# Local attention with its projections as three fp32r products, and a longer software pipeline

### What does this kernel compute?

```python
def _layer(x, wqkv, qs, ksc, wo, lg, lb, w1, b1, w2, b2):
    h = shift_token(x)               # second half of the channels from the token before
    q, k, v = jnp.split(h @ wqkv, 3, axis=-1)
    q, k, v = (to_heads(q), to_heads(k), to_heads(v))
    q = l2norm(q) * qs
    k = l2norm(k) * ksc
    q, k = rotary_xpos(q, k)         # q*cos*scale + rotate_half(q)*sin*scale
    o = local_attention(q, k, v)     # softmax over the own and the former window
    x = x + o @ wo
    ...
```

### What does the change do?

In `local_attention` x, the weights of q, k and v and the swapped weights are split into an fp32r part (ScalarE) and the rest (VectorE, GpSimd for v), and each product of `project`, `rotate` and `project_v` becomes three fp32r matmuls. The sums of squares stay in float32. The weights and x are split in pieces, the later ones inside the first three steps. Norms are now taken two steps after the projection, scores three, mix four, the output five; scores go first in TensorE's step, and `copy_out` moves from ScalarE to VectorE. The output projection comes one step later in each sequence, and the whole runs N+6 steps in place of N+5. To make room the experts' weights no longer hold a region from the start: they are loaded at the start of stage M and of stage C, each in a block of its own.

```diff
-    last = N + 5
+    last = N + 6
 
 
     def v_piece(t):
         return t % pairs if t < N and t % pairs < 2 else None
 
     def finished(t):
-        return t // pairs - 2 if t % pairs == 0 and 0 <= t // pairs - 2 < SEQS else None
+        return t // pairs - 2 if t % pairs == 1 and 0 <= t // pairs - 2 < SEQS else None
 
     uses = {}
     for t in range(last):
-        if 0 <= t - 4 < N:
-            uses["out", t - 4] = len(uses) + 1
+        if 0 <= t - 5 < N:
+            uses["out", t - 5] = len(uses) + 1
         if v_piece(t) is not None:
             uses["v", t // pairs, v_piece(t)] = len(uses) + 1
         if finished(t) is not None:
             uses["add", finished(t)] = len(uses) + 1
 
...
     with ExitStack() as ctx:
-        xs = net.sbuf("l_x", [P, SEQS, LEN], ctx=ctx)
-        swapped = net.sbuf("l_swapped", [P, 2 * inner], ctx=ctx)
+        x_high = net.sbuf("l_xh", [P, SEQS, LEN], F32R, ctx=ctx)
+        x_rest = net.sbuf("l_xr", [P, SEQS, LEN], F32R, ctx=ctx)
+        w_high = net.sbuf("l_wh", [P, 5 * inner], F32R, ctx=ctx)
+        w_rest = net.sbuf("l_wr", [P, 5 * inner], F32R, ctx=ctx)
         cos = net.sbuf("l_cos", [P, 2, LEN], ctx=ctx)
         sin = net.sbuf("l_sin", [P, 2, LEN], ctx=ctx)
         sq = net.sbuf("l_sq", [P, 2, 2 * LEN], ctx=ctx)
         straight = net.sbuf("l_straight", [P, 2, 2 * LEN], ctx=ctx)
-        turned_by = net.sbuf("l_turnedby", [P, 2, 2 * LEN], ctx=ctx)
+        turned_by = net.sbuf("l_turnedby", [P, 3, 2 * LEN], ctx=ctx)
         size = net.sbuf("l_size", [P, 2, 2 * LEN], ctx=ctx)
...
+        def swapped_part(w, at, c, b):
+            halves = w[:, at * inner:(at + 2) * inner].rearrange("p (n h b d) -> p n h b d", n=2, b=2, d=dim // 2)
+            return halves[:, :, 2 * c:2 * c + 2, b, :]
+
         with nc.Block(no_gpsimd_drain=True) as block:
             @block.tensor
             def _(pe):
                 def side(key):
                     if uses[key] > 1:
                         pe.wait_ge(s.side_read, uses[key] - 1)
+
+                def three(out, w, wr, m, mr):
+                    pe.matmul(out, w, m, start=True, stop=False)
+                    pe.matmul(out, w, mr, start=False, stop=False)
+                    return pe.matmul(out, wr, m, start=False, stop=True)
...
                 def project(u):
                     r, c = u // pairs, u % pairs
                     if c == 0:
-                        pe.wait_ge(s.x_ready, r // 2 + 1)
-                        pe.wait_ge(s.shifted, r // 2 + 1)
+                        pe.wait_ge(s.x_rest, r // 2 + 1)
+                    if r == 0:
+                        pe.wait_ge(s.w_rest, 3 * c + 1)
                     if u >= 1:
                         pe.wait_ge(s.cos_ready, u)
                     for n in range(2):
-                        done = pe.matmul(proj_ps[:, n, :], weights[:, n * inner + c * P:n * inner + (c + 1) * P],
-                                         xs[:, r, :], start=True, stop=True)
+                        of = slice(n * inner + c * P, n * inner + (c + 1) * P)
+                        done = three(proj_ps[:, n, :], w_high[:, of], w_rest[:, of], x_high[:, r, :], x_rest[:, r, :])
                     done.then_inc(s.proj_ready, 1)
 
                 def rotate(u):
                     r, c = u // pairs, u % pairs
-                    if u == 0:
-                        pe.wait_ge(s.weights_ready, 2)
-                    else:
+                    if r == 0:
+                        pe.wait_ge(s.w_rest, 3 * c + 3)
+                    if u >= 1:
                         pe.wait_ge(s.sin_ready, u)
                     for n in range(2):
-                        done = pe.matmul(rot_ps[:, n, :], swapped[:, n * inner + c * P:n * inner + (c + 1) * P],
-                                         xs[:, r, :], start=True, stop=True)
+                        of = slice((3 + n) * inner + c * P, (3 + n) * inner + (c + 1) * P)
+                        done = three(rot_ps[:, n, :], w_high[:, of], w_rest[:, of], x_high[:, r, :], x_rest[:, r, :])
                     done.then_inc(s.rot_ready, 1)
 
                 def mix(u):
...
-                    pe.matmul(side_ps[:, :], xs[:, r, n * P:(n + 1) * P], weights[:, 2 * inner:3 * inner],
-                              start=True, stop=True).then_inc(s.side_ready, 1)
+                    if r == n == 0:
+                        pe.wait_ge(s.v_rest, 1)
+                    of, v = slice(n * P, (n + 1) * P), slice(2 * inner, 3 * inner)
+                    three(side_ps[:, :], x_high[:, r, of], x_rest[:, r, of], w_high[:, v], w_rest[:, v])\
+                        .then_inc(s.side_ready, 1)
 
                 def project_out(r):
                     pe.wait_ge(s.side_read, uses["out", pairs * r + pairs - 1])
@@ -1218,19 +1236,19 @@
                     done.then_inc(s.side_ready, 1)
 
                 for t in range(last):
+                    if 0 <= t - 3 < N:
+                        scores(t - 3)
                     if 0 <= t - 1 < N:
                         sum_squares(t - 1)
-                    if 0 <= t - 2 < N:
-                        scores(t - 2)
-                    if 0 <= t - 3 < N:
-                        turn(t - 3)
                     if 0 <= t - 4 < N:
-                        turn_out(t - 4)
+                        turn(t - 4)
+                    if 0 <= t - 5 < N:
+                        turn_out(t - 5)
                     if t < N:
                         project(t)
                         rotate(t)
-                    if 0 <= t - 3 < N:
-                        mix(t - 3)
+                    if 0 <= t - 4 < N:
+                        mix(t - 4)
                     if v_piece(t) is not None:
                         project_v(t // pairs, v_piece(t))
                     if finished(t) is not None:
...
-                def shift(m):
-                    for r in (2 * m, 2 * m + 1):
-                        done = act.activation(xs[64:P, r, 1:LEN], x[64:P, r * LEN:(r + 1) * LEN - 1], ACT.Copy)
-                    done.then_inc(s.shifted, 1)
-
-                def swap():
-                    of = weights[:, 0:2 * inner].rearrange("p (h b d) -> p h b d", b=2, d=dim // 2)
-                    to = swapped[:, :].rearrange("p (h b d) -> p h b d", b=2, d=dim // 2)
+                def split_x(m):
+                    two = slice(2 * m, 2 * m + 2)
+                    of = x[:, 2 * m * LEN:2 * (m + 1) * LEN].rearrange("p (r t) -> p r t", r=2)
+                    act.activation(x_high[0:64, two, :], of[0:64, :, :], ACT.Copy)
+                    act.activation(x_high[64:P, two, 1:LEN], of[64:P, :, 0:LEN - 1], ACT.Copy)
+                    act.activation(x_high[64:P, two, 0:1], of[64:P, :, 0:1], ACT.Copy, scale=0.0).then_inc(s.x_high, 1)
+
+                def split_w(c):
+                    act.activation(straight_part(w_high, c), straight_part(weights, c), ACT.Copy).then_inc(s.w_high, 1)
                     for b in range(2):
-                        act.activation(to[:, :, b, :], of[:, :, 1 - b, :], ACT.Copy).then_inc(s.weights_ready, 1)
+                        act.activation(swapped_part(w_high, 3, c, b), swapped_part(weights, 0, c, 1 - b), ACT.Copy)\
+                           .then_inc(s.w_high, 1)
+
+                def split_v():
+                    act.activation(w_high[:, 2 * inner:3 * inner], weights[:, 2 * inner:3 * inner], ACT.Copy)\
+                       .then_inc(s.v_high, 1)
 
                 def norms(u):
                     act.wait_ge(s.clamped, u + 1)
@@ -1263,13 +1287,6 @@
                     if u >= 2:
                         act.wait_ge(s.mixed, u - 1)
                     act.activation(turned[:, u % 2, :, :], tp[:, :, :], ACT.Copy).then_inc(s.turned_read, 1)
-
-                def copy_out(u):
-                    r, c = u // pairs, u % pairs
-                    act.wait_ge(s.side_ready, uses["out", u])
-                    if c == 0 and r >= 2:
-                        act.wait_ge(s.side_ready, uses["add", r - 2])
...
@@ -1296,21 +1313,23 @@
                                    side_ps[:, :].rearrange("p (h d) -> p h d", d=dim), ACT.Copy)\
                        .then_inc(s.side_read, 1)
 
-                shift(0)
-                swap()
-                for m in range(1, SEQS // 2):
-                    shift(m)
+                split_x(0)
+                split_w(0)
+                split_v()
+                split_w(1)
                 for t in range(last):
-                    if 0 <= t - 1 < N:
-                        norms(t - 1)
-                    if 0 <= t - 3 < N:
-                        copy_turned(t - 3)
+                    if 0 <= t - 2 < N:
+                        norms(t - 2)
                     if 0 <= t - 4 < N:
-                        copy_out(t - 4)
+                        copy_turned(t - 4)
                     if t < N:
                         squares(t)
-                    if 0 <= t - 2 < N:
-                        exponentials(t - 2)
```

(145 more changed lines are left out.)

### Where does the old version spend its time?

One profiled execution on the slowest core, in us unless ns is written; L12 is line 12 of the kernel. 1 busy time (PEld: TensorE's weight loads), 2 busy tenths in 40 slices (PEclk: granted clock), 3 DMA queues, 4 the chain that ended last, 5 costly groups with the idle time before them and its releaser, 6 DMA issues. The chain is left out here.

```text
span 3198.1 us, 51318 instructions
## 1 busy us (share of the span) xinstructions
PE 2735.7 (86%) x18016; PEld 1899.9 (59%) x18016; DVE 1961.8 (61%) x3487; ACT 1610.2 (50%) x3670; POOL 1107.7 (35%) x881
## 2 busy tenths in 40 slices
PE   7988997998577766999898799889599899995998
PEld 4755664665233334888566466568377577774776
DVE  4644554654577775666555465467566477776564
ACT  4456565665434444555565565545355433232554
POOL 1222222322145433777222322235077400000576
PEclk9999998999798888999999899899699999997999
DMA  4000000000000000000100000000144000000442
GB/s 208 2 1 1 1 1 1 1 1 1 0 0 0 0 0 28 31 36 14 63 1 2 0 2 2 1 1 2 37 124 119 14 1 1 1 1 1 120 122 64
DMA packets 9987, 80.56 MB, mean 25 GB/s; under 512 B 1640, under 2 KB 1640, under 8 KB 2280
## 3 DMA queue, kind: packets, MB, share of 16 engines
q1 hardware_dynamic: 9744, 77.39, 7.6%
HBM read 76.01 MB, written 1.38 MB: 24 GB/s over the span
## 5 line engine op out<-in xcount | busy, mean ns | idle before, releaser
L366 POOL TENSOR_TENSOR e_hr<-e_hidden,e_hh 128x512 fp32r<-128x512 f32 x392 | 505.9, 1293 | 274.5 <-ACT e_hh L328 273.9
L1322 POOL TENSOR_TENSOR l_turnedby<-l_turnedby,l_straight 128x512 f32<-128x512 f32 x128 | 200.4, 1566 | 563.9 <-DVE l_turnedby L1369 563.9
L384 DVE TENSOR_TENSOR e_acted<-e_gate,spread 128x512 f32<-128x512 f32 x304 | 210.3, 692 | 189.4 <-ACT e_gate L344 179.6
L832 ACT ACTIVATE t_probs<-t_sc,t_negmax 65x256 f32<-65x256 f32 (+2 forms) x384 | 164.7, 437 | 318.0 <-DVE t_negmax L931 317.0
L344 ACT ACTIVATE e_gate<-e_gate 128x512 f32<-128x512 f32 x304 | 176.9, 582 | 272.0 <-PE e_gate L282 272.0
L393 DVE TENSOR_TENSOR e_hidden<-e_acted,e_up 128x512 f32<-128x512 f32 x328 | 225.6, 688 | 72.7 <-PE e_up L282 35.7
L358 POOL TENSOR_TENSOR e_wr<-w_experts,e_wh 128x384 fp32r<-128x384 f32 (+1 forms) x66 | 80.4, 1218 | 540.1 <-ACT e_wh L322 540.1
L328 ACT ACTIVATE e_hh<-e_hidden 128x512 fp32r<-128x512 f32 x392 | 244.8, 625 | 11.4 <-DVE e_hidden L393 6.8
L1362 DVE TENSOR_TENSOR l_straight<-l_proj,l_cos 128x512 f32<-128x512 f32 x128 | 88.6, 692 | 241.8 <-ACT l_sq L1278 241.8
L1832 POOL TENSOR_TENSOR m_hc<-m_state,m_c 128x1024 f32<-128x1024 f32 x64 | 151.4, 2367 | 242.5 <-DVE m_state L1899 186.7
L1257 ACT ACTIVATE l_size<-l_size 128x512 f32<-128x512 f32 x128 | 81.1, 633 | 263.2 <-DVE l_size L1350 263.2
(11 more groups left out here) (276 smaller groups left out, 6792.1 us busy)
## 6 DMA issues: line engine op xcount, KB each, us to landing
spread<-share_dram SPq DMA_DIRECT2D x24, 1024.0 KB, 4.7
spread<-share_dram SPq DMA_DIRECT2D x8, 896.0 KB, 5.4
w_experts<-w_e_dram SPq DMA_DIRECT2D x1, 6144.0 KB, 36.5
spread<-share_dram SPq DMA_DIRECT2D x8, 768.0 KB, 5.6
spread<-share_dram SPq DMA_DIRECT2D x8, 640.0 KB, 6.2
w_experts<-w_h_dram SPq DMA_DIRECT2D x1, 4800.0 KB, 14.2
spread<-share_dram SPq DMA_DIRECT2D x8, 512.0 KB, 6.3
w_f<-w_f_dram SPq DMA_DIRECT2D x1, 3213.0 KB, 16.0
```

Of the source, the lines that this page charges most:

```text
L366: pool.tensor_tensor(hid_rest[:, n % 3, :], hidden[:, n % 2, :], hid_high[:, n % 3, :].bitcast(F32), ALU.subtract).then_inc(s.hidden_rest, 1)
L384: dve.tensor_tensor(acted[:, n % 2, :], gate_ps[:, n % 2, :], cut(spread[:, i % 2, :], g), ALU.mult).then_inc(s.weighted, 1)
L832: last = act.activation(probs[0:rows, h % 3, at:at + w], sc[0:rows, h % 2, at:at + w], ACT.Exp, bias=neg_max[0:rows, h, n:n + 1], accum_ou ...
L1322: pool.tensor_tensor(turned_by[:, u % 2, :], turned_by[:, u % 2, :], straight[:, u % 2, :], ALU.add)\
```

### What were the times without the change?

| | |
|---|---|
| time, median of 3 runs | 3198.65 us (3196.22 to 3198.87) |
| the profiled execution | 3199.84 us; span 3198.1 us |
| busy in the span | PE 2735.7 us (86%), DVE 1961.8 (61%), ACT 1610.2 (50%), POOL 1107.7 (35%) |
| local attention, 300 to 440 us | 22 steps, so 6.36 us each; granted clock 0.98 in the stretch from 268 to 460 us |
| starts of four steps in a row (first matmul of the squares) | 322.24, 328.17, 333.14, 338.69 us, and then 347.9 us after the step with the output projection |
| float32 128x512 on VectorE, ScalarE, GpSimd | 0.69, 0.60, 1.57 us |

### What happened to the run time?

New time over old: 0.995, so faster.

The changed kernel takes 3182.51 us (median of 5 runs, 3178.65 to 3185.57) against 3198.65 for the kernel before (5 runs in the same session): ratio 0.995, 95% interval 0.9936 to 0.9965. That is faster, by 16 us where 45 were forecast.

What follows compares the result with a forecast made beforehand. TensorE was taken as nearly gapless in local attention, waiting for q and k and for copied values. Saving 64 us there, less 20 for splitting and the extra step, nets about 45: 3152 us, range 3105 to 3182.

Steps and rivals of the forecast that it cites:

- The new ring: Steady local-attention steps: the chain from scores through squares, projection, squaring and exponentials ends last, 5.2 us, not TensorE's work.
- What bounded the kernel before: Steady local attention: TensorE nearly gapless, waiting for q and k (14.9 us in 22 steps) and copied values (7.9 us).
- The step that failed: Local attention's four calls: four steps fall from 25.7 to 23.7 us, giving 64 us over 32 sequences.
- The count: Local attention's four calls: the saving per four steps applies over 32 sequences, 128 steps in all.
- The size: Four steps from 25.7 to 23.7 us: without output projection 5.2 to 5.4 each, with it 9.2 to about 7.8.
- The ends: Splitting at the start and the extra step at the end of each local-attention call: about 5 us lost, 20 in all.
- The late loads of the experts' weights: Loads before the experts: should be hidden behind the scan and the attention in front of them.
- The other side: Local attention: VectorE, taking over the output copy, becomes the ring at some 6.5 us a step: 3235 us; slower given 0.06.

### Why the prediction had the direction right and the gain wrong

**Main cause.** 45 us were forecast and 16 came, because the splitting that the fp32r products need takes back nearly all that they save; what is left is what the longer lags bring without them. The longer lags alone, with the float32 products kept, took 3182.14 us against 3182.51 for the whole change. The three fp32r products on top of them shorten the steady part of the four calls by 33 us (682.2 to 648.9), and the splitting takes 29 of it back: 22 us in the first four steps of the calls (66.7 to 89.0), 5 before them and 2 in the drain, the emptying of the pipeline. The 4 us that are left in these traces do not show in the medians. So the direction is owed to the lags, and not, as forecast, to the lags and the products together. With the splits inside the first three steps left out (later products use the first pieces again) the kernel took 3158.31 us in one run, 24 less.

**The new ring: right.** It was forecast that steps would end on a chain through scores, squares, transposes, projection, squaring and exponentials, 5.2 us. The steps without values take 5.26. With the sums of squares moved behind the projections, same work, they take 4.68 and the kernel 3144.85 us.

**What bounded the kernel before: half right.** It was put down to a nearly gapless TensorE that waits for q and k. In the steps without values the bound was a ring of VectorE and ScalarE with no matmul in it, 5.73 us here (timelines of VectorE and ScalarE in the kernel before, in order of time):

```profile
333.83 0.68 DVE L1377 TENSOR_TENSOR l_qk<-l_turnedby,l_size 128x512 f32<-128x512 f32 x1
...
334.98 0.68 DVE L1350 TENSOR_SCALAR l_size<-l_ss 128x512 f32<-128x512 f32 x1
...
335.69 0.63 ACT L1257 ACTIVATE l_size<-l_size 128x512 f32<-128x512 f32 x1 [2.07 <-DVE l_size L1350]
...
337.72 0.60 ACT L1278 ACTIVATE l_sq<-l_proj 128x512 f32<-128x512 f32 x1
...
338.36 0.69 DVE L1362 TENSOR_TENSOR l_straight<-l_proj,l_cos 128x512 f32<-128x512 f32 x1 [2.01 <-ACT l_sq L1278]
...
339.56 0.68 DVE L1377 TENSOR_TENSOR l_qk<-l_turnedby,l_size 128x512 f32<-128x512 f32 x1
```

With the products made faster in the old order these steps stayed at 5.74; only the step with values (5.93 to 5.74) and the one with the output projection (8.49 to 8.02) got shorter, and that kernel took 3235.61 us, 37 more than before. So taking work off TensorE gave nothing in the steps without values; the lags had to break the ring first.

**The step that failed: 2.0 us saved in each of 32 groups of four steps, 64 us.** Both factors were too large. The four calls saved 42 us in their steady part (691.1 to 648.9).

*The count.* The 2.0 us were multiplied as if every step were steady. Steady are 27 of the 31 distances from step to step in each call, so 27 groups of four in the four calls. Of the 22 us missing, about 11 are the size (0.42 us in 27 groups) and the rest the filling and emptying steps.

*The size.* Four steps were to go from 25.7 to 23.7 us; they went from 25.90 to 24.32, 1.58 in place of 2.0. The step with values took 5.53 (5.2 to 5.4 forecast) and the one with the output projection 8.26 (7.8 forecast). In that one the values are done 5.53 us after the scores began, TensorE then sits 0.93 us (0.78 of it in the row of the wait) until ScalarE has copied them out of the PSUM tile that they share with the output, and the output projection takes 1.80. The work taken off TensorE was also less than reckoned: project and rotate save 0.23 us a step, not 0.34. With the new lags they take, from the start of the projection to that of the mix, 1.82 us in float32 and 1.59 in fp32r: a projection falls from 0.87 to 0.79 us and not to 0.70, since the first of its six matmuls takes 0.20 us and only the other five the 0.12 that was estimated.

**The ends: right in sum, by chance.** 20 us were given back for splitting at the start and the extra step. Measured: start 5.7, first four steps 7.4, drain 9.4, together 22.5. But the splits inside the first steps, for which nothing was put in, cost 24 us, and the lags, whose effect on the filling was not counted, gave 15 back (81.6 to 66.7 with the lags alone).

**The late loads of the experts' weights: right.** The scan with its norms in front of the experts takes the same before and after (384.4 and 383.4 us from its first matmul to the next norm), and the load lands in 17.6 us where the early one took 36.5.

**The other side: it did not come.** It was feared that VectorE, with the copy of the output that it takes over, would become the ring at some 6.5 us a step, 26 for four. Four took 24.32, and with the copy back on ScalarE the kernel took 3183.27 us and four steps again 24.32.

### What carries over to other kernels?

Before work is taken off the busiest engine, follow one steady step around: if the ring that sets it (the chain of waits that closes on itself once a step) holds no instruction of that engine, the work comes off for nothing until the ring is broken. In the new ring the order within the engine counts: 0.96 us of squares moved out of it brought 38 us. Preparing operands for a faster product is paid in the filling steps, in instruction lists that run in order; count those apart from the steady ones, with both signs, since a longer lag can also make the pipeline fill faster. Where two parts of a change are tried, try each alone: here one had all of the gain and the other, alone, a loss.

### What did the runs show of the hardware?

In the changed kernel a subtraction of VectorE (`l_wr`) that begins just after an add or a subtraction of 128x512 on GpSimd lasts until 0.15 to 0.28 us after the end of that one. One of 128x128 takes 277 to 279 ns as a rule and up to 1392; one of 128x256 411 to 1458. Two of 128x128 in a row began at 283.71 us, just after an add of GpSimd (283.61, for 1.34), and took 1.58 together: the first ended 0.15 us after the add, and the second took its 0.28. The one of 128x256 that had begun at 283.38, before the add, took its 0.42. Beside GpSimd's copies the picture is mixed: that second one of 128x128 ran with a copy and took no longer, and the subtraction of 64x512 at 285.22 took 1.09 in place of 0.68. The Trainium skill, "GPSIMD Engine Reference", section "Specifications", says that GpSimd shares its SBUF interfaces with VectorE, with contention for instructions with two SBUF inputs or in a two-port mode. The trace agrees for the subtractions, which have two SBUF inputs, with these numbers. The multiplication of 64x2, with one SBUF input, took 166 to 1141 ns; in which mode it ran the trace does not show.

It goes the other way as well: GpSimd's add of 128x512 had a median of 1582 ns before, when VectorE's normalising was running as it began, and 1268 after, when none was. In the new order with float32 products it is 1269, in the old order with fp32r products 1580, so it goes with the order and not with the splitting.

The splits that VectorE does inside the first three steps take 6.5 us a call without any stretching, which adds 3.9 (both summed over the rows of one call). How much of the 24 us that these splits cost in the four calls is stretching, how much the work itself and how much TensorE's clock behind the wait was not separated.
